# An fp8 cross-attention stage: the order of its units, fills and projections on four engines

## What was changed

TensorE, ScalarE and VectorE do the same operations in layer 2's attention in another order. On GpSimd the two splits of wo stand earlier among the factors, and the split of wq and the factors of KX1 later. The rounding of layer 3's wq and wp moves from the end of this stage to layer 1's feed-forward stage, and their loads with it. The numbers of KX1 and VX0 are exchanged.

```diff
--- before.py
+++ after.py
@@ -961,6 +961,8 @@
             for i, src in enumerate((d.l1_gate, d.l1_up, d.l1_down, d.l1_expert)):
                 dst = m.route[:, :, :] if i == 0 else m.w256[:, i - 1]
                 e.dma_start(dst, src.rearrange("(c p) n -> p c n", p=P)).then_inc(m.l1_w, 16)
+            for dst, src in ((m.w3[:, 0], d.l3_wq), (m.w3[:, 1], d.l3_wp)):
+                e.dma_start(dst, src.rearrange("(c p) n -> p c n", p=P)).then_inc(m.l3_w, 16)
 
         @block.tensor
         def _(e):
@@ -998,6 +1000,11 @@
         def _(e):
             ch = m.dve
             dve_norm(e, ch, m, n_norm, m.x, m.xn)
+            e.wait_ge(m.l3_w, 32)
+            for i in range(2):
+                ch(e.tensor_reduce(m.am[:, 0:2], m.w3[:, i], AX_X, ALU.max, apply_absolute_value=True))
+                dve_fake_quant(e, ch, m, m.am[:, 0:2], [(m.w3[:, i, o, :], m.w3[:, i, o, :]) for o in range(2)], m.l3_wfq)
+                e.wait_ge(m.l3_wfq, i + 1)
             e.wait_ge(m.logits, 2)
             ch(e.tensor_copy(m.lg[:, :, :], m.ps[:, 2, 0:NT * EXPERTS].rearrange("p (t n) -> p t n", n=EXPERTS)))
             for t in range(NT):
@@ -1037,11 +1044,11 @@
 
 
 Q, QX, K, V = range(4)
-Q0, Q1, K0, V0, QX0, QX1, KX0, VX0, KX1, VX1 = range(10)
+Q0, Q1, K0, V0, QX0, QX1, KX0, KX1, VX0, VX1 = range(10)
 FILLS = 10
 FILL_BANK = {Q0: 6, Q1: 6, K0: 6, V0: 3, QX0: 5, QX1: 3, KX0: 6, VX0: 3, KX1: 5, VX1: 6}
 FIRST_BANK = {Q0: 6, Q1: 3, K0: 5, V0: 4}
-TAKEN = [Q0, Q1, V0, K0, QX0, QX1, KX0, VX0, KX1, VX1]
+TAKEN = [Q0, Q1, V0, K0, QX0, QX1, VX0, KX0, VX1, KX1]
 NORMED = [Q0, Q1, K0, QX0, QX1, KX0, KX1]
 
 
@@ -1098,8 +1105,6 @@
             for i, (src, c) in enumerate(((d.l2f_gate, DC), (d.l2f_up, DC), (d.l2f_down, L2_I // P))):
                 e.dma_start(m.wf3[:, i, :].rearrange("p (c n) -> p c n", c=c),
                             src.rearrange("(c p) n -> p c n", p=P)).then_inc(m.l2f_w, 16)
-            for dst, src in ((m.w3[:, 0], d.l3_wq), (m.w3[:, 1], d.l3_wp)):
-                e.dma_start(dst, src.rearrange("(c p) n -> p c n", p=P)).then_inc(m.l3_w, 16)
             e.dma_start(m.wkv3[:, :, :], d.l3_wkv.rearrange("(c p) n -> p c n", p=P)).then_inc(m.l3_wkv, 16)
             e.dma_start(m.b3[:, 0:2], d.l3_bq).then_inc(m.l3_par, 16)
             e.dma_start(m.b3[:, 2:4], d.l3_bk).then_inc(m.l3_par, 16)
@@ -1199,76 +1204,76 @@
                 scores(n0, 0)
                 e.wait_ge(m.l2_wx, 32 * g + 32)
                 fill(g, KX0)
+                turn_rows(g, QX0)
+
+                scores(n0, 1)
                 if not first:
                     project(g - 1, n0 - UNITS, 3)
-                turn_rows(g, QX0)
-
-                scores(n0, 1)
+                out_of(g, QX0)
+                fill(g, KX1)
+                turn(n0, 0)
                 turn_rows(g, QX1)
-                turn(n0, 0)
+
+                scores(n0, 2)
+                values(n0, 0)
                 out_of(g, QX1)
                 fill(g, VX0)
-                values(n0, 0)
-
-                scores(n0, 2)
                 turn_rows(g, KX0)
+
+                scores(n0, 3)
                 turn(n0, 1)
-                fill(g, KX1)
-                values(n0, 1)
-
-                scores(n0, 3)
-                turn(n0, 2)
                 out_of(g, KX0)
                 fill(g, VX1)
-                values(n0, 2)
-
-                out_of(g, VX0)
+                turn(n0, 2)
+
                 scores(n0, 4)
                 turn_rows(g, KX1)
+                out_of(g, VX1)
+                if not last:
+                    e.wait_ge(m.l2_qs, g + 2)
+                    fill(g + 1, Q0)
+                values(n0, 1)
                 turn(n0, 3)
+                values(n0, 2)
+
+                out_of(g, KX1)
+                scores(n0, 5)
+                values(n0, 3)
+                if not last:
+                    turn_rows(g + 1, Q0)
                 project(g, n0, 0)
-                values(n0, 3)
-                out_of(g, VX1)
+                turn(n0, 4)
+                if not last:
+                    out_of(g + 1, Q0)
+                    fill(g + 1, Q1)
+
+                scores(n0, 6)
+                project(g, n0, 1)
+                turn(n0, 5)
+                values(n0, 4)
+
+                scores(n0, 7)
+                values(n0, 5)
                 if last:
                     e.wait_ge(m.l2f_sum, 1)
                     e.matmul(m.ps[:, 6, 0:3], m.ones[:, :], m.wsum[:, 0:3], start=True, stop=True).then_inc(m.l2f_tot, 1)
                 else:
-                    e.wait_ge(m.l2_qs, g + 2)
-                    fill(g + 1, Q0)
-
-                scores(n0, 5)
-                turn(n0, 4)
-                values(n0, 4)
-
-                scores(n0, 6)
-                if not last:
-                    turn_rows(g + 1, Q0)
-                turn(n0, 5)
-                if not last:
-                    out_of(g + 1, Q0)
-                    fill(g + 1, Q1)
-                project(g, n0, 1)
-                values(n0, 5)
-
-                scores(n0, 7)
-                if not last:
                     turn_rows(g + 1, Q1)
                 turn(n0, 6)
                 if not last:
                     out_of(g + 1, Q1)
                     e.wait_ge(m.l2_w, 32 * (g + 1) + 32)
                     fill(g + 1, K0)
+                    e.wait_ge(m.probs, ONE + n0 + 8)
+                    fill(g + 1, V0)
+                turn(n0, 7)
                 values(n0, 6)
-
-                turn(n0, 7)
-                if not last:
-                    fill(g + 1, V0)
-                project(g, n0, 2)
                 if not last:
                     e.wait_ge(m.l2_qxs, g + 2)
                     e.wait_ge(m.pt_out, ONE + 2 * (n0 + 8))
                     fill(g + 1, QX0)
                 values(n0, 7)
+                project(g, n0, 2)
                 if not last:
                     turn_rows(g + 1, K0)
                     out_of(g + 1, V0)
@@ -1366,57 +1371,54 @@
 
             def group(g, last):
                 n0 = U0 + UNITS * g
+                rows(g, QX0)
                 exp(n0, 0)
-                rows(g, QX0)
+                take(g, QX0)
                 rows(g, QX1)
-                take(g, QX0)
-
+                exp(n0, 1)
+                turned(n0, 0)
                 take(g, QX1)
-                turned(n0, 0)
-                exp(n0, 1)
+
                 rows(g, KX0)
-                out(g, n0, 0)
-
+                exp(n0, 2)
+                take(g, VX0)
                 take(g, KX0)
                 turned(n0, 1)
-                exp(n0, 2)
-                take(g, VX0)
-                out(g, n0, 1)
-
-                turned(n0, 2)
                 exp(n0, 3)
                 rows(g, KX1)
+                out(g, n0, 0)
+
+                take(g, VX1)
+                take(g, KX1)
+                turned(n0, 2)
+                out(g, n0, 1)
+                exp(n0, 4)
                 out(g, n0, 2)
-                take(g, KX1)
-
-                take(g, VX1)
                 turned(n0, 3)
-                exp(n0, 4)
-                out(g, n0, 3)
-
-                turned(n0, 4)
-                exp(n0, 5)
                 if not last:
                     rows(g + 1, Q0)
-                out(g, n0, 4)
+                out(g, n0, 3)
 
                 if not last:
                     take(g + 1, Q0)
+                exp(n0, 5)
+                turned(n0, 4)
+                exp(n0, 6)
                 turned(n0, 5)
-                exp(n0, 6)
+                out(g, n0, 4)
                 if not last:
                     rows(g + 1, Q1)
                 out(g, n0, 5)
 
                 if not last:
                     take(g + 1, Q1)
+                exp(n0, 7)
                 turned(n0, 6)
-                exp(n0, 7)
-                out(g, n0, 6)
-
                 turned(n0, 7)
                 if not last:
                     take(g + 1, V0)
+                out(g, n0, 6)
+                if not last:
                     rows(g + 1, K0)
                 out(g, n0, 7)
                 if not last:
@@ -1525,11 +1527,6 @@
                 ch(e.tensor_scalar(m.wf3[:, i, :], m.wf3[:, i, :], m.wr[:, i:i + 1], 1.0, ALU.mult, ALU.min))
                 e.tensor_scalar(m.wf3[:, i, :], m.wf3[:, i, :], -1.0, ROUND, ALU.max, ALU.add).then_inc(m.l2f_wr, 1)
 
-            def quantise_weight(i):
-
-                ch(e.tensor_reduce(m.am[:, 0:2], m.w3[:, i], AX_X, ALU.max, apply_absolute_value=True))
-                dve_fake_quant(e, ch, m, m.am[:, 0:2], [(m.w3[:, i, o, :], m.w3[:, i, o, :]) for o in range(2)], m.l3_wfq)
-
             def group(g, last):
                 n0 = U0 + UNITS * g
                 e.tensor_copy(m.smg[:, :].rearrange("p (k h) -> p k h", h=2),
@@ -1537,54 +1534,49 @@
                 negmax(n0, 0)
                 stats(g, QX1)
                 normalise(n0, 0)
+                negmax(n0, 1)
                 stats(g, KX0)
-
-                negmax(n0, 1)
```

(61 more changed lines are left out.)

## The program it belongs to

```python
q = _ln(fp8_linear(ln_out, wq), ...)      # 8 groups x 2 heads x 128, per batch 256 rows
k = _ln(fp8_linear(ln_out, wk), ...)      # 8 groups x 128
v = fp8_linear(ln_out, wv)
core = _gqa(q, k, v)                      # softmax(q k^T / sqrt(128)) v, over 256 rows
qx = _ln(fp8_linear(ln_out, wqx), ...)
kx, vx = split(cond @ w_kv_x.T); kx = _ln(kx)
xout = _gqa(qx, kx, vx)                   # the same over 512 context rows
catq = _div_clamp_fp8(concat(core, xout), proj_smooth)   # rounding to fp8
return catq @ wproj.T * (proj_in_scale * proj_w_scale)
```

## Where the time went without the edit

| | |
|---|---|
| time, median of 3 (lowest to highest) | 1226.29 us (1219.73 to 1227.54) |
| the profiled execution, its time and its span | 1229.04 us, 1227.3 us |
| PE / PEld busy | 984.3 us (80%) / 802.8 us (65%) |
| DVE / ACT / POOL busy | 776.0 us (63%) / 564.2 us (46%) / 326.2 us (27%) |
| mean granted PE clock | 0.896 |

### Its profile

One profiled execution on the slowest core, in us unless ns is written; L12 is line 12 of the kernel. 1 busy time (PEld: TensorE's weight loads), 2 busy tenths in 40 slices (PEclk: granted clock), 3 DMA queues, 4 the chain that ended last, 5 costly groups with the idle time before them and its releaser, 6 DMA issues. The chain is left out here.

```text
span 1227.3 us, 19371 instructions
## 1 busy us (share of the span) xinstructions
PE 984.3 (80%) x5986; PEld 802.8 (65%) x5986; DVE 776.0 (63%) x2061; ACT 564.2 (46%) x1332; POOL 326.2 (27%) x329
## 2 busy tenths in 40 slices
PE   4798989896998654898989888989887656697697
PEld 4687878785996433777767677768674344344576
DVE  4575758575334359677777767676878867675333
ACT  1453545352222202556666666656654522475233
POOL 3022222231661031333342433333330110010152
PEclk8798999897998876899999999999999976679699
DMA  6001010001110043010101010000000321410110
GB/s 192 17 1 44 0 43 0 0 1 36 54 54 5 26 130 102 9 42 11 43 9 43 16 35 26 26 26 26 17 1 1 66 46 40 103 32 1 39 56 26
DMA packets 43479, 44.35 MB, mean 36 GB/s; under 512 B 5906, under 2 KB 39442, under 8 KB 43026
## 3 DMA queue, kind: packets, MB, share of 16 engines
q1 hardware_dynamic: 43430, 43.72, 12.7%
HBM read 38.30 MB, written 3.83 MB: 34 GB/s over the span
## 5 line engine op out<-in xcount | busy, mean ns | idle before, releaser
L1621 POOL TENSOR_TENSOR sb_late_hrs<-sb_late_hve,sb_mhalf 128x4 f32<-128x4 f32 x56 | 56.8, 1015 | 298.2 <-DVE sb_late_hve L1489 298.2
L196 PE MATMUL ps<-sb_ident,sb_prob 128*128 128x128 f32 x640 | 93.0, 287 | 31.8 <-DVE sb_prob L185 31.8
L196 PEld LDWEIGHTS ps<-sb_ident,sb_prob 128*128 128x128 f32 x640 | 77.4, 147 | 49.5 <-issue 35.6
L1315 ACT ACTIVATE sb_late_qxn<-ps,sb_late_hnb,sb_late_hrs 128x128 f32<-128x128 f32 x224 | 84.5, 468 | 36.8 <-POOL sb_late_hnb L1622 36.8
L1347 ACT ACTIVATE sb_prob<-ps,sb_bias 128x512 f32<-128x512 f32 (+1 forms) x128 | 73.3, 583 | 36.5 <-DVE sb_bias L1496 36.5
L185 DVE TENSOR_SCALAR sb_prob<-sb_prob,sb_rinv 128x512 f32<-128x512 f32 (+1 forms) x192 | 87.1, 496 | 3.4
L100 POOL TENSOR_TENSOR sb_rstd<-sb_veps,sb_mhalf 128x4 f32<-128x4 f32 x9 | 9.1, 1009 | 246.4 <-DVE sb_veps L91 214.8
L1477 DVE BATCH_NORM_STATS2 sb_late_hst<-ps 128x6 f32<-128x128 f32 x224 | 49.7, 285 | 35.5 <-PE ps L1137 35.4
L1495 DVE TENSOR_REDUCE sb_nmax<-ps 128x2 f32<-128x512 f32 (+1 forms) x64 | 61.0, 953 | 16.1 <-PE ps L1174 16.1
L219 PE MATMUL ps<-sb_late_probT,sb_late_v 128*128 128x256 f32 x256 | 61.6, 384 | 11.0 <-ACT sb_late_probT L1358 11.0
L433 ACT ACTIVATE sb_l_probTa<-ps 128x512 fp32r<-128x512 f32 x64 | 34.8, 595 | 72.4 <-PE ps L196 72.4
(11 more groups left out here) (372 smaller groups left out, 2990.8 us busy)
## 6 DMA issues: line engine op xcount, KB each, us to landing
sb_wo<-in_l_wproj SPq DMA_DIRECT2D x16, 256.0 KB, 2.8
sb_l0f_gu<-in_l_gu SPq DMA_DIRECT2D x10, 352.0 KB, 3.1
sb_l_kst<-l_k_scratch SPq DMA_DIRECT2D x8, 400.0 KB
sb_l3f_gu<-in_l_gu SPq DMA_DIRECT2D x9, 256.0 KB, 2.7
sb_wq<-in_l_wq SPq DMA_DIRECT2D x4, 512.0 KB, 4.4
sb_wo<-in_l_wo SPq DMA_DIRECT2D x4, 512.0 KB, 3.6
sb_wq<-in_l_wq SPq DMA_DIRECT2D x8, 256.0 KB, 3.1
sb_wq<-in_l_wqx SPq DMA_DIRECT2D x8, 256.0 KB, 3.1
```

The source lines that it names most:

```text
L196: last = e.transpose(m.ps[:, 4 + k // 2, at:at + P], m.prob[:, u % 2, t, k * P:(k + 1) * P], m.ident[:, :])
L1315: last = e.activation(m.rows[:, j % 2, i * P:(i + 1) * P], m.ps[:, bank_of(f, first), i * P:(i + 1) * P], ACT.Identity, scale=m.hrs[:, j, ...
L1621: ch(e.tensor_tensor(m.hrs[:, j, :], m.hve[:, j, :], m.mhalf[:, 0:4], ALU.pow))
```

## Expected

TensorE was taken to set the pace in layer 2's attention, but not alone, with waits inside dependent chains. Waits 32, clock 4 and moved roundings 3 sum to 39 us off, so 1187 us, range 1168 to 1212 us.

## On the chip

Run time went down by 3.9%.

The changed kernel takes 1179.70 us (median of 4, 1172.27 to 1183.27); the kernel before, run beside it, takes 1223.01 us. The ratio is 0.9609, 95% interval 0.9577 to 0.9641: faster by 3.9%. The profiled execution took 1183.27 us with a span of 1181.5 us, where that of before had 1227.3 us.

A forecast was written before the change was run, and what follows sets the result against it.

The forecast's parts named there:

- the term at the end: End of layer 2's stage: moving both roundings of layer 3's weights away was to save about 3 us.
- A group lasts 55.1 us: Layer 2's attention: length of one group before the change, taken as 722.01 - 666.89 = 55.1 us.
- Waits left, about 2 by walking the lists and 3 with a margin: Layer 2's attention: of some 7 us of TensorE waits per group about 3 stay; 4 us back, 32 in all.
- The clock, 0.5 us a group: Layer 2's attention, clock 0.97: fewer waits should return about 0.5 us per group, 4 us in all.
- The moved rounding of layer 3's weights, 3 us: Ahead of the last quantise, where TensorE then waits 3.00 us: moving both roundings saves about 3 us.
- The other half of the step: Layer 1, ahead of the logits: VectorE's 8.65 us of idling takes most of the moved work at no cost.
- The way to be slower: Layer 2's attention: ScalarE's list late, 2.25 us more wait per group, 18 us, 1244 us; slower by over 1%: 0.03.
- a division behind the fp8 rounding: Layer 2's attention: TensorE's longest wait in a group, 2.25 us, is for a division standing behind VectorE's fp8 rounding.

## Review

### Why the prediction was right, and where it was off

**The main cause.** Layer 2's attention runs in 8 groups of heads, with the same lists of work on each engine. TensorE set the pace there and waited 6.98 us in a group of 58.17 us, always for the next link of a chain that ran on another engine. The new lists put work of other units, fills and projections into those places. 1.50 us of waits are left and a group lasts 51.57 us. The 8 groups together became 46.6 us shorter and the rest of the program 0.8 us longer, which makes the 45.8 us between the two profiled spans. Of the 6.6 us of a group 5.3 come from shorter waits and 1.3 from TensorE's clock, which stays at its full level: a group of the old kernel that kept the full clock took 56.86 us. With only GpSimd's list put back into its old order a group lasted 53.25 us: the order on TensorE, ScalarE and VectorE carries 4.9 of the 6.6 us (the clock among them), GpSimd's move 1.7.

| a steady group, us | GpSimd's old list | GpSimd's new list |
|---|---|---|
| old lists on the other engines | 58.17 | 61.02 |
| new lists on the other engines | 53.25 | 51.57 |

**Time and direction: right.** 1187 us was forecast with 1168 to 1212 as the range, and 1179.7 measured: 43.3 us off the kernel measured beside it, where 39 were forecast. (The forecast started from 1226.3 us; from there it is 46.6.) The sum came this near partly because its errors ran against each other: the waits and the clock were put too low, the term at the end too high.

**"A group lasts 55.1 us": wrong, without harm.** I subtracted the starts of two fills that look alike in the view, QX1 of one group and QX0 of the next. From QX1 to QX1 it is 725.06 - 666.89 = 58.17 us. The waits inside were counted right (7 us), and the saving was worked out from them.

**Waits left, about 2 by walking the lists and 3 with a margin: too many.** It was 1.50 us, so 5.5 us a group came back, not 4. The walk named their kind rightly: 0.96 and 0.32 us are scores that wait for an exponential. The margin for queues wasn't needed.

**The clock, 0.5 us a group: too small.** In the kernel before the granted clock of a group was 0.97: behind the wait of 2.25 us TensorE ran part of the way at the lower of its two levels (1.2 instead of 2.4 GHz), and eight projection products took 2.06 us. In the one steady group of six with a clock of 1.00 the same products took 1.19 us; it had 7.17 us of waits, the one of 2.25 us among them, and was 1.31 us shorter. The changed kernel has 1.00 in all six. The Trainium skill (TensorE: Matmul & The Clock Gate, "What's actually happening") says that the default is the throttled state and activity releases it; the traces fit this as far as they go, since the low clock came right behind a wait, but the same wait left the clock of one group at 1.00, which they do not explain.

**The moved rounding of layer 3's weights, 3 us: most of it was not there to save.** The wait ahead of the last projection fell only from 3.00 to 2.57 us, because that projection hangs on the chain of the last values, their copy (0.47 us) and the fp8 rounding (2.3 us), with or without the weights in between: in the kernel before, VectorE was done with them at 954.43 us and the last copy ended at 954.49. What did stand in the way was the second weight's rounding behind it: VectorE took up the finished y 0.88 us after TensorE had closed it (959.53 against 958.65), and 0.12 us after in the changed kernel (913.29 against 913.17). The other half of the step, that layer 1 takes the moved work at no cost, held: the rounding ended 0.02 us behind the products of the logits there. The last group got 3.44 us shorter as a whole, with its order changed too; the move wasn't run by itself, so its own worth, by these rows under 1 us, is an estimate.

**The way to be slower, ScalarE's list becoming the late one with one more wait of 2.25 us a group: not seen.** All 1.50 us of waits left end with ScalarE, but not because its list was late: ahead of the exponentials that TensorE waits for, ScalarE idled 1.60 and 0.78 us for VectorE's row maxima. VectorE was late, by these rows, because small operations of 0.16 and 0.17 us took 1.01 and 1.13 us beside a split on GpSimd, right ahead of the row maximum. With GpSimd's old list the waits were 3.10 us, and ScalarE had idled in the same way.

**What the prediction did not see: GpSimd.** It put the 2.25 us of waiting down to a division behind the fp8 rounding. Putting the division first, alone, gave no gain (1232.5 against 1228.7 us): the projection behind the turning then waited 2.26 us. The rounding was slow, 4.9 instead of 2.3 us, because a split on GpSimd ran beside it. Delaying that one split, alone, brought 1228.7 to 1207.1 us (ratio 0.9809). So the division ahead of the rounding is worth nothing while the projection of the same pair stands right behind the turning; that it pays once the projection is moved away is argued, and was not run by itself. And the change's own GpSimd list is no gain by itself: on the old lists it cost 26.6 us (1253.4 against 1226.8 us), through a wait of 3.70 us behind stretched operations (2.25 before) and one of 2.50 us (0.57 before) for factors that stood behind a split.

**First half and second half.** With the new order in the first half of the group only, and GpSimd's factors kept clear of the late split, a group lasted 55.2 us, 3.0 us less than before, and the second half's order, with that split back in its new place, brought the other 3.6. The 3.6 us are waits alone, at an equal clock of 1.00; of the 3.0 us 1.3 are the clock, and how much of the rest is the first half's order and how much the place of GpSimd's splits stays open, since the one delayed split alone gave 55.2 us as well.

### What to carry to other kernels

When a chain runs over several in-order engines, list the waits of the pacing engine in one steady period, put independent work of the same engine exactly there, and measure the period between the same instruction of two rounds. Moving one link of a chain forward is worth nothing while the next consumer stands right behind it. Before blaming the order, see whether a slow link is slow because of a neighbour: here VectorE's operations beside GpSimd's splits took 2 to 4 times their time, and one added wait on GpSimd gave 3.0 us a group where the whole rewrite gave 6.6. And compare periods at the same granted clock: 1.3 us of either gain were the clock.

### What the hardware showed that was not expected

VectorE and GpSimd took turns where VectorE worked on SBUF tensors beside one of GpSimd's splits of a weight. A VectorE operation of 0.29 us took 1.17 us beside a GpSimd one of 1.04 us and ended 0.14 us after it; those of 0.69 us took 1.48 and 1.63 us; and GpSimd's last one took 1.59 us instead of the 1.27 us that it mostly takes in the changed kernel. Small operands did not help: an operation on 128x4 elements went from 0.17 to 1.13 us. But not every GpSimd instruction does it: beside the power on 128x4 elements that makes the factors (1.01 us, at 673.40 us of the changed kernel) VectorE's operations kept their 0.29, 0.29 and 0.69 us. The row maximum, which reads PSUM, kept its 1.23 us beside a split (at 625.90 us of the kernel with the delayed split; 1.22 us alone). The Trainium skill (SBUF — State Buffer, "Who interferes with whom") says that the two share a pair of ports, that a VectorE instruction contends for it in a 2-port mode, or with two SBUF inputs against a GpSimd instruction that reads SBUF, that whoever comes first holds it for a whole instruction while the other fully blocks, and that a reduction never contends on trn2. The stretched rows fit the first part. The row maximum fits the second, but as it reads PSUM it is no test of reductions from SBUF.

Equal waits did not always cost the clock. With the division first, TensorE waited 2.26 us once in each group, and the granted clock was 1.00 in five of six steady groups and 0.97 in one; before, it waited 2.25 us in each, and the clock was 0.97 in five of six and 1.00 in the last. With the new first half and the old second half of a group, five of six groups had 0.97 and one had 1.00, with the same order of work. What decides it was not looked into.
